# First cross-attention of a decoder: context buffers of their own, weight casts on ScalarE, low parts on VectorE

## The chip, the core and the metric

One core of a Trainium2 chip runs the whole kernel in one launch. The metric is the device time of that launch in microseconds (us); less is better. The engines are TensorE (PE; its weight loads are listed as PEld), VectorE (DVE), ScalarE (ACT), GpSimd (POOL) and SyncE (SP), which here only issues transfers. Each has an instruction queue of its own that runs in order, and they meet at semaphores.

## What is computed

Two decoder layers over 16 sequences of 112 tokens with 256 features, and a context of 375 rows for each. Each layer is self-attention, cross-attention on the context and a mixture-of-experts stage. The change touches the cross-attention of the first layer:

```python
x = x + _L0_attn_ref(_layernorm(x), w_qkv, w_proj, b_proj)
x = x + _L0_xattn_ref(ctx_1024, _layernorm(x), mask, ...)
# in _L0_xattn_ref(x, latents, mask, ...): 16 heads of 64, INNER = 1024
xn = layernorm(x, ln_x_g, ln_x_b)
ln = layernorm(latents, ln_l_g, ln_l_b)
q = (ln @ Wq).reshape(b, m, h, d)
kv = concatenate([xn @ Wkv, ln @ Wkv], axis=1)      # 375 + 112 keys
qn, kn = rmsnorm(q, qn_g) * scale, rmsnorm(k, kn_g)
sim = where(padded_mask, einsum(qn, kn), max_neg)
out = einsum(softmax(sim), v).reshape(b, m, h * d) @ Wout + bout
```

## The kernel before

All five engines run hand-written programs, stage by stage: first self-attention, first cross-attention, router, experts, and the same three for the second layer. X (112 x 16 x 256) stays in SBUF. One large buffer, the arena, holds the working tiles of all stages; the carvers (the functions `t(...)` from line 183 on) lay a stage's tiles over those of the stage before. Another, `weights`, does the same for weights.

**Products of the cross-attention.** Activations and weights are each split into a rounded high part and a low part (the number minus its high part), and a projection is the sum of three products: high by high, high by low, low by high. `cross0_project` (line 1779, products at line 1797) does one half of 512 columns with six products. Per batch there are 18 halves, p = 0 and 1 for q, 2 to 9 for k, 10 to 17 for v. The weights' high parts, `c0_q_hi` (2048 elements a partition) and `c0_kv_hi` (4096), lie over buffers of the self-attention; their low parts are written over the weights themselves. They are made once: the casts on VectorE (lines 1111 and 1112, in its `cross0`), the subtractions on GpSimd (line 747, in its `cross0`).

**A batch's way in.** SP loads the context and the mask (`load_context`, line 538, into `c0_ctx` and `c0_mask_in`, two sets). VectorE takes the statistics of context and latents (`cross0_stats`, part "stats", lines 994 to 1003); GpSimd raises the variances to -1/2 (`cross0_deviations`, lines 686, 687 and 691); VectorE normalizes the latents (1006 to 1015), the context ("context", line 1019, three instructions) and the latents again ("latents", 1029); TensorE transposes all of it (`cross0_context`, helper at line 1663); ScalarE writes it to `c0_xnT` with gain and offset (`cross0_context`, line 1499); VectorE casts that to the high part ("high", line 1024); GpSimd subtracts to get the low part (`cross0_low`, line 699). Then projections may start. For the first batch these steps stand one behind the other ahead of the batch loop.

**The batch loop** (`unrolled_cycles`) is written out by hand: a cycle has 16 steps in which a batch's projections overlap with the softmax of the batch before and the way in of the batch after. In the opening cycle only the first batch's projections and the second batch's way in are there. In it, per half p below 10: ScalarE squares and keeps the product (1531, 1532), VectorE sums the squares (1074, 1077), GpSimd raises to -1/2 (714) and multiplies (720), TensorE transposes (1663), ScalarE keeps that (1546, 1548). GpSimd's order in a cycle begins with the deviations of the batch after.

**The handover.** SP waits for the last two outputs of the self-attention (`at_x`) before it issues the first context loads, as `c0_ctx` and the masks lie over attention's buffers. GpSimd waits for the same and then writes six pads and four copies of pads (`c0_pads`, lines 731 to 741). VectorE waits for the pads, makes `c0_gain` (1109), casts both weights, and begins the first batch's statistics when its loads are there. GpSimd computes the deviations, subtracts both weights (`c0_w_split`) and then does the first low part. TensorE transposes the first batch and waits for both subtractions.

Of the kernel before, what the change touches and what calls it, by code (L numbers as in the profile page):

```python
# [7 lines left out]
F32 = mybir.dt.float32  # L8
# [3 lines left out]
ALU = mybir.AluOpType  # L12
# [3 lines left out]
B, L, D = 16, 112, 256  # L16
S2 = 375
H, DH = 16, 16
DX = 64
INNER = H * DX  # L20
KC = D // 128
HALF = B // 2
CT, CTR = 3, S2 // 3
KEYS = 488
# [52 lines left out]
def decoder(nc, a, const, out):  # L77

    with ExitStack() as ctx:
# [28 lines left out]
        def ready(name, s, n, k=None):  # L108
            return reached(name, s, n, k, 0)
# [87 lines left out]
        at_neg, at_sum, at_inv = [t(L, H) for _ in two], [t(L, H) for _ in two], [t(L, H) for _ in two]  # L197
        at_bias_rows = t(H, 2 * L - 1)
        at_oT, at_y = [t(128, H // GR, L) for _ in two], [t(L, D) for _ in two]

        f0_w1, f0_w2 = [t(128, KC, F0) for _ in two], [t(128, FC, D) for _ in two]
        f0_in, f0_inT = [t(128, 2, W) for _ in range(4)], [t(128, KC, TILE) for _ in two]
# [15 lines left out]
        c0_q_hi = carver(c0_rounded_q, KC * INNER)(128, KC, INNER)  # L218
        c0_q_lo, c0_kv_lo = tw(128, KC, INNER), tw(128, KC, 2 * INNER)
        c0_xnT_hi.append(tw(128, KC, KEYS))  # L220
        c0_ctx = [t(CTR, CT, D) for _ in two]
        c0_mask_in = [t(L, 96) for _ in two]
        c0_mask = [t(L, KEYS) for _ in two]
# [2 lines left out]
        c0_sq = [t(KR, INNER // 2) for _ in two]  # L226
        c0_raw, c0_kn = ([t(KR, INNER // 2) for _ in range(3)] for _ in range(2))
        c0_ms, c0_unit_rs = [t(KR, H // 2) for _ in range(3)], [t(KR, H // 2) for _ in range(3)]
        c0_qT = [t(128, H // 2, L) for _ in two]
        c0_kT = [t(128, H // 2, KEYS) for _ in two]  # L230

        c0_V0, c0_V1 = t(KR, KCH, INNER // 2), [t(KR, KCH, INNER // 2) for _ in two]
        c0_P = [t(L, KEYS) for _ in two]
        c0_PT = [t(KR, KCH * L) for _ in range(4)]
# [111 lines left out]
        def unrolled_cycles(cycle):  # L346

            order = [(b % 2, b // 2) for b in range(B)]
            for b in range(-1, B + 1):
                done, now, coming, later = (order[i] if 0 <= i < B else None for i in (b - 1, b, b + 1, b + 2))  # L350
                cycle(now, done, coming, later)
# [134 lines left out]
        def _(sp):  # L486
# [45 lines left out]
            sp.dma_start(relbias[:], skewed).then_inc(relbias_loaded, 16)  # L532


            for s in two:
                sp.wait_ge(*ready("at_x", s, HALF - 1))

            def load_context(s, n):
                b = n * 2 + s

# [100 lines left out]
        def _(gp):  # L641
# [84 lines left out]

            def cross0():
                for s in two:
                    gp.wait_ge(*ready("at_x", s, HALF - 1))

                for s in two:
                    gp.memset(c0_xnT[s][:, :, KEYS - 1:KEYS], 0.0).then_inc(c0_pads, 1)
                    gp.memset(c0_mask[s][:, S2:KEYS - 1], 0.0).then_inc(c0_pads, 1)
                    gp.memset(c0_mask[s][:, KEYS - 1:KEYS], MASKED).then_inc(c0_pads, 1)
                gp.wait_ge(c0_pads, 6)
                pad = slice(KEYS - 1, KEYS)
                for s in two:
                    gp.tensor_copy(c0_xnT_hi[s][:, :, pad], c0_xnT[s][:, :, pad]).then_inc(c0_pads, 1)
                gp.wait_ge(c0_pads, 8)
                for s in two:  # L740
                    gp.tensor_copy(c0_xnT_lo[s][:, :, pad], c0_xnT_hi[s][:, :, pad].bitcast(F32)).then_inc(c0_pads, 1)
                for part in ("rows", "latents"):
                    cross0_deviations((0, 0), part)

                for at, (low, whole, high) in enumerate(((c0_q_lo, c0_q, c0_q_hi), (c0_kv_lo, c0_kv, c0_kv_hi))):
                    gp.wait_ge(c0_w_hi, at + 1)
                    gp.tensor_tensor(low, whole, high.bitcast(F32), ALU.subtract).then_inc(c0_w_split, 1)
                cross0_low((0, 0))
                unrolled_cycles(cross0_cycle)

# [86 lines left out]
        def _(v):  # L837
# [265 lines left out]
            def cross0():  # L1103
                for s in two:
                    v.wait_ge(*ready("at_x", s, HALF - 1))
                v.wait_ge(c0_pads, 10)
                v.wait_ge(loaded["c0"], 16 * C0_LOADS)

                v.scalar_tensor_tensor(c0_gain, c0_gq, XSCALE, c0_gk, ALU.mult, ALU.mult).then_inc(c0_gain_ready, 1)
                v.wait_ge(c0_gain_ready, 1)  # L1110
                v.tensor_copy(c0_q_hi, c0_q).then_inc(c0_w_hi, 1)
                v.tensor_copy(c0_kv_hi, c0_kv).then_inc(c0_w_hi, 1)
                for part in ("stats", "normalize", "context", "latents", "high"):
                    cross0_stats((0, 0), part)
                unrolled_cycles(cross0_cycle)

            def router():
# [318 lines left out]
        def _(act):  # L1436
# [56 lines left out]
            def cross0_context(later):  # L1493

                s, n = later
                act.wait_ge(*ready("c0_xnT_psum", s, n))
                for c in range(KC):
                    for lo, hi, gain, offset in ((0, S2, c0_gx, c0_bx), (S2, S2 + L, c0_gl, c0_bl)):
                        ins = act.activation(c0_xnT[s][:, c, lo:hi], bank[6 + c][:, lo:hi], ACT.Identity,
                                             bias=offset[:, c:c + 1], scale=gain[:, c:c + 1])  # L1500
                ins.then_inc(sems["c0_xnT_ready"][s], 1)
# [50 lines left out]

            def cross0():
                act.wait_ge(c0_gain_ready, 1)
                cross0_context((0, 0))
                unrolled_cycles(cross0_cycle)

# [103 lines left out]
        def _(pe):  # L1661
# [115 lines left out]
            def cross0_project(coming, done, p):  # L1777

                s, n = coming
                kind, rows, j, half = C0_HALF[p]  # L1780
                if p == 0:
                    pe.wait_ge(*ready("c0_xnT_split", s, n))

                if p < 2:
                    pe.wait_ge(*before("c0_half_kept", s, n, C0_HALVES - 1 + p))
                elif p == C0_OUT_SEQ + 1:
                    if done:
                        pe.wait_ge(*ready("c0_y_ready", *done))
                else:
                    pe.wait_ge(*ready("c0_half_kept", s, n, p if p == C0_OUT_SEQ else p - 1))  # L1790
                at, high, low = (S2, c0_q_hi, c0_q_lo) if kind == "q" else (j * KR, c0_kv_hi, c0_kv_lo)
                col = (INNER if kind == "v" else 0) + half * 512

                parts = [(x, w, c) for c in range(KC) for x, w in
                         ((c0_xnT_hi[s], high), (c0_xnT_hi[s], low), (c0_xnT_lo[s], high))]
                for i, (x, w, c) in enumerate(parts):
                    ins = pe.matmul(bank[c0_bank(coming, p)][0:rows, :], x[:, c, at:at + rows], w[:, c, col:col + 512],  # L1797
                                    start=i == 0, stop=i == len(parts) - 1)
                ins.then_inc(sems["c0_unit_psum"][s], 1)
# [94 lines left out]
            def cross0():  # L1894

                for s in two:
                    pe.wait_ge(*ready("at_x", s, HALF - 1))
                pe.wait_ge(c0_pads, 10)
                pe.wait_ge(loaded["c0"], 16 * C0_LOADS)
                cross0_context((0, 0))  # L1900
                pe.wait_ge(c0_w_split, 2)
                unrolled_cycles(cross0_cycle)

            def router():
# [275 lines left out]
```

## Time and profile before

| | |
|---|---|
| median of three runs | 2487.13 us (2483.59 to 2488.01) |
| time of the profiled execution | 2481.85 us |
| its span, first to last instruction | 2480.0 us |
| busy: TensorE, VectorE, ScalarE, GpSimd | 2153.6 (87%), 1347.9 (54%), 1222.2 (49%), 795.4 (32%) us |
| mean granted TensorE clock | 0.952 |
| moved by DMA in the slices 62 to 124, 124 to 186 and 186 to 248 us | 26, 0 and 15 GB/s |
| first cross-attention, from the first context load to the start of the router | 221.9 to about 1245 us |

Positions such as "255.85" are microseconds from the start of the span. A row of a timeline gives start, duration, engine, line of the kernel, operation, output <- input with shapes, and in brackets the idle time of the engine in front of it with what ended it. Instructions that differ only in position are merged, with xN behind them. A granted clock of 1.00 is 2.4 GHz, one of 0.50 is 1.2 GHz.

### The profile page before, as it was taken

How to read it: one execution, taken by the hardware profiler on the slowest of the kernel's cores; microseconds unless marked ns; L12 is line 12 of the kernel's file. 1: busy time of each engine (PE TensorE's matmuls, PEld its weight loads, DVE VectorE, ACT ScalarE, POOL GpSimd, SP SyncE). 2: the span in 40 equal slices, each digit the busy share in tenths (PEclk: the TensorE clock that was granted, in tenths of full speed). 3: DMA queues.
4: the chain of work that ended last, by engine and by line, in shares of the span. 5: the costliest groups of instructions: out<-in, count | busy, mean ns of one | idle time of the engine just before them, and what ended most of it. 6: DMA issues, size and time to landing. Idle time of an engine off the chain costs nothing.

```text
span 2480.0 us, 45321 instructions
## 1 busy us (share of the span) xinstructions
PE 2153.6 (87%) x14858; PEld 1478.5 (60%) x14858; DVE 1347.9 (54%) x4359; ACT 1222.2 (49%) x4238; POOL 795.4 (32%) x709
## 2 busy tenths in 40 slices
PE   5884899999999999999841999977876999999898
PEld 3553677777777777777531888865554555554343
DVE  3665455555555555565451000007884767676576
ACT  4773555555555555555410221116773767767211
POOL 2334655555544555554025121223332000000000
PEclk9997899999999999999955999998998999999899
DMA  9100000000000000000017666640000000000000
GB/s 227 26 0 15 8 8 8 8 8 8 8 8 8 8 8 8 9 7 1 1 26 215 196 182 191 180 113 1 0 0 26 15 18 12 19 12 1 6 11 13
DMA packets 83608, 100.46 MB, mean 41 GB/s; under 512 B 10402, under 2 KB 76292, under 8 KB 83204
## 3 DMA queue, kind: packets, MB, share of 16 engines
q1 hardware_dynamic: 75876, 89.32, 12.2%
q0 software_dynamic: 7584, 9.21, 2.2%
q8 instruction: 87, 1.43, 0.2%
q14 instruction: 61, 0.50, 0.1%
HBM read 84.04 MB, written 20.02 MB: 42 GB/s over the span
## 4 chain that ended last, share of the span: by engine, by line
PE 61%; issue 22%; DVE 6%; ACT 5%; POOL 3%; DMA 1%; DVEq 0%; SPq 0%; POOLq 0%; ACTq 0%
PE bank L1797 17%; PE bank L1663 10%; PE bank L1950 6%; PE bank L1963 6%; PE bank L1823 5%; PE bank L1886 5%; PE bank L2100 5%; ACT arena L1450 3%; PE bank L1753 2%; PE bank L1809 2%; DVE arena L870 2%; POOL sorted_rows L777 1%; PE bank L1842 1%; PE bank L1676 1%; PE bank L2122 1%
## 5 line engine op out<-in xcount | busy, mean ns | idle before, releaser
L1663 PE MATMUL bank<-ident,arena 112*122 112x112 f32 (+5 forms) x3172 | 427.9, 269 | 231.7 <-DMA arena<-sorted_rows 53.8
L1663 PEld LDWEIGHTS bank<-ident,arena 112*122 112x122 f32 (+5 forms) x3172 | 350.0, 140 | 378.2 <-issue 155.1
L1509 ACT ACTIVATE arena<-arena 112x488 f32<-112x488 f32 x256 | 180.7, 706 | 346.6 <-DVE arena L1056 346.6
L1604 ACT ACTIVATE arena<-bank,arena 125x112 f32<-125x112 f32 x768 | 264.3, 393 | 122.7 <-DVE arena L1310 122.6
L1797 PE MATMUL bank<-c_rounded 128*122 128x512 f32 x768 | 291.2, 409 | 7.3 <-DVE X L1098 7.3
L714 POOL TENSOR_TENSOR arena<-arena,power 122x8 f32<-122x8 f32 (+1 forms) x160 | 262.0, 1637 | 109.0 <-DVE arena L1077 105.9
L1056 DVE CUSTOM_DVE_ANT_0 arena<-bank,arena 112x488 f32<-112x488 f32 x256 | 169.3, 661 | 192.2 <-PE bank L1823 191.7
L1084 DVE COPY arena<-bank 122x448 f32<-122x448 f32 x256 | 160.4, 627 | 189.9 <-PE bank L1663 189.2
L1450 ACT ACTIVATE arena<-arena 112x112 f32<-112x112 f32 x512 | 192.6, 381 | 78.8 <-DVE arena L870 78.8
L669 POOL TENSOR_TENSOR arena<-arena 112x448 f32<-112x448 f32 x128 | 120.5, 941 | 257.7 <-DVE arena L878 257.6
L1227 DVE TENSOR_SCALAR arena<-bank,arena 128x256 f32<-128x256 f32 x42 | 18.4, 481 | 328.4 <-PE bank L1963 328.4
L1797 PEld LDWEIGHTS bank<-c_rounded 128*122 128x122 f32 x768 | 141.1, 184 | 79.6 <-issue 25.6
L1604 ACT ACTIVATION_READ_ACCUMULATOR arena<-bank,arena 125x1 f32 x768 | 186.0, 246 | 0.0
L720 POOL TENSOR_TENSOR arena<-arena 122x512 f32<-122x512 f32 (+1 forms) x160 | 169.0, 1056 | 27.7 <-POOL arena L714 22.8
L2054 PE MATMUL bank<-arena 128*125 128x448 f32 x384 | 176.4, 557 | 1.3 <-issue 1.2
L1583 ACT ACTIVATE arena<-bank 128x512 f32<-128x512 f32 x84 | 50.3, 598 | 228.6 <-PE bank L1950 228.6
L1950 PE MATMUL bank<-arena 128*128 128x256 f32 x672 | 150.8, 382 | 1.5 <-issue 0.8
L1963 PE MATMUL bank<-arena 128*128 128x256 f32 x672 | 148.9, 378 | 0.0
L790 POOL DMA_INDIRECT token_sums<-arena x42 | 65.0, 1548 | 248.5 <-DVE arena L1227 242.1
L1310 DVE TENSOR_REDUCE arena<-bank 125x4 f32<-125x448 f32 x192 | 119.3, 622 | 46.5 <-PE bank L2054 43.0
L1950 PEld LDWEIGHTS bank<-arena 128*128 128x128 f32 x672 | 128.5, 191 | 20.6 <-issue 2.1
L1823 PE MATMUL bank<-arena 64*112 64x488 f32 x512 | 137.7, 615 | 0.0
(220 smaller groups left out, 4073.6 us busy)
## 6 DMA issues: line engine op xcount, KB each, us to landing
arena<-in_L_ffn_w SPq DMA_DIRECT2D x42, 1024.0 KB, 5.1
arena<-in_ctx SPq DMA_DIRECT2D x32, 375.0 KB
sorted_rows<-const_blank_rows SPq DMA_DIRECT2D x1, 5418.0 KB, 32.5
arena<-sorted_rows SPq DMA_DIRECT2D x21, 258.0 KB, 5.1
weights<-in_L_xattn_Wkv SPq DMA_DIRECT2D x1, 2048.0 KB, 13.8
weights<-in_L_ffn_We SPq DMA_DIRECT2D x2, 1024.0 KB
X<-in_x SPq DMA_DIRECT2D x1, 1792.0 KB, 10.0
token_sums<-X SPq DMA_DIRECT2D x1, 1792.0 KB, 16.9
```

The lines of the kernel that those rows point to most:

```text
L714: gp.tensor_tensor(c0_unit_rs[i][0:rows, :], c0_ms[i][0:rows, :], power[0:rows, 0:8], ALU.pow)\
L720: gp.tensor_tensor(c0_kn[i][0:rows, :].rearrange("p (h d) -> p h d", d=DX), c0_raw[i][0:rows, :].rearrange("p (h d) -> p h d", d=DX), c0_u ...
L1056: v.tensor_tensor_reduce(c0_P[h % 2], bank[h % 2][0:L, 0:KEYS], c0_mask[s], -1.0, HUGE, ALU.add, ALU.min, c0_neg[s][:, h:h + 1])\
L1450: ins = act.activation(at_P[s][:, h, :], at_P[s][:, h, :], ACT.Exp, bias=at_neg[s][:, h:h + 1], scale=-1.0, accum_out=at_sum[s][:, h:h + 1])
L1509: act.activation(c0_P[h % 2], c0_P[h % 2], ACT.Exp, bias=c0_neg[s][:, h:h + 1], scale=-1.0, accum_out=c0_sum[s][:, h:h + 1]).then_inc(sems ...
L1604: ins = act.activation(c1_P[c][:, j, g * L:(g + 1) * L], bank[u % 4][0:CTR, g * L:(g + 1) * L], ACT.Exp, bias=c1_neg[:, c, at:at + 1], acc ...
L1663: return pe.transpose(dst, src, ident[0:rows, 0:rows])
L1797: ins = pe.matmul(bank[c0_bank(coming, p)][0:rows, :], x[:, c, at:at + rows], w[:, c, col:col + 512], start=i == 0, stop=i == len(parts) - 1)
L1823: pe.matmul(bank[half][0:L, 0:KEYS], c0_qT[s][rows, h // 2, :], c0_kT[s][rows, h // 2, :], start=True, stop=True).then_inc(sems["c0_score_ ...
L1950: ins = pe.matmul(bank[j][:, f % 2 * TILE:(f % 2 + 1) * TILE], f0_w1[s][:, c, f * 128:(f + 1) * 128], f0_inT[s][:, c, :], start=c == 0, st ...
L1963: ins = pe.matmul(bank[5 + s][:, half * D:(half + 1) * D], f0_hT[s][:, f, half * 128:(half + 1) * 128], f0_w2[s][:, f, :], start=f == 0, s ...
L2054: pe.matmul(bank[u % 4][0:CTR, 0:GR * L], c1_kT[s][:, c, j * CTR:(j + 1) * CTR], c1_qT[s][:, c, :], start=True, stop=True).then_inc(sems[" ...
```

## The change

Four edits. (1) The tiles of the arena are laid out anew: `c0_qT` and `c0_kT` move to where `c0_ctx` was, over attention's buffers, and `c0_ctx` with all behind it starts at element 16785, behind the last of attention's tiles. SP's wait for the self-attention in front of the context loads goes. (2) GpSimd writes the four mask pads ahead of its wait for the self-attention. (3) The weights' casts go from VectorE to ScalarE, in three pieces of 2048 elements (q, and the k and the v columns), ahead of the first context eviction. (4) The subtractions go from GpSimd to VectorE, in the same three pieces: q in front of the first high part, k and v behind it and ahead of the batch loop. TensorE waits for one piece ahead of the loop, for the second at p = 2 and for the third at p = 10 of every batch.

```diff
@@ -197,6 +197,7 @@
         at_neg, at_sum, at_inv = [t(L, H) for _ in two], [t(L, H) for _ in two], [t(L, H) for _ in two]
         at_bias_rows = t(H, 2 * L - 1)
         at_oT, at_y = [t(128, H // GR, L) for _ in two], [t(L, D) for _ in two]
+        ATTENTION = 16785
 
         f0_w1, f0_w2 = [t(128, KC, F0) for _ in two], [t(128, FC, D) for _ in two]
         f0_in, f0_inT = [t(128, 2, W) for _ in range(4)], [t(128, KC, TILE) for _ in two]
@@ -218,6 +219,9 @@
         c0_q_hi = carver(c0_rounded_q, KC * INNER)(128, KC, INNER)
         c0_q_lo, c0_kv_lo = tw(128, KC, INNER), tw(128, KC, 2 * INNER)
         c0_xnT_hi.append(tw(128, KC, KEYS))
+        c0_qT = [t(128, H // 2, L) for _ in two]
+        c0_kT = [t(128, H // 2, KEYS) for _ in two]
+        t(128, ATTENTION - C0_ROUNDED - H // 2 * 2 * (L + KEYS))
         c0_ctx = [t(CTR, CT, D) for _ in two]
         c0_mask_in = [t(L, 96) for _ in two]
         c0_mask = [t(L, KEYS) for _ in two]
@@ -226,9 +230,6 @@
         c0_sq = [t(KR, INNER // 2) for _ in two]
         c0_raw, c0_kn = ([t(KR, INNER // 2) for _ in range(3)] for _ in range(2))
         c0_ms, c0_unit_rs = [t(KR, H // 2) for _ in range(3)], [t(KR, H // 2) for _ in range(3)]
-        c0_qT = [t(128, H // 2, L) for _ in two]
-        c0_kT = [t(128, H // 2, KEYS) for _ in two]
-
         c0_V0, c0_V1 = t(KR, KCH, INNER // 2), [t(KR, KCH, INNER // 2) for _ in two]
         c0_P = [t(L, KEYS) for _ in two]
         c0_PT = [t(KR, KCH * L) for _ in range(4)]
@@ -532,9 +533,6 @@
             sp.dma_start(relbias[:], skewed).then_inc(relbias_loaded, 16)
 
 
-            for s in two:
-                sp.wait_ge(*ready("at_x", s, HALF - 1))
-
             def load_context(s, n):
                 b = n * 2 + s
 
@@ -726,12 +724,12 @@
 
             def cross0():
                 for s in two:
-                    gp.wait_ge(*ready("at_x", s, HALF - 1))
-
-                for s in two:
-                    gp.memset(c0_xnT[s][:, :, KEYS - 1:KEYS], 0.0).then_inc(c0_pads, 1)
                     gp.memset(c0_mask[s][:, S2:KEYS - 1], 0.0).then_inc(c0_pads, 1)
                     gp.memset(c0_mask[s][:, KEYS - 1:KEYS], MASKED).then_inc(c0_pads, 1)
+                for s in two:
+                    gp.wait_ge(*ready("at_x", s, HALF - 1))
+                for s in two:
+                    gp.memset(c0_xnT[s][:, :, KEYS - 1:KEYS], 0.0).then_inc(c0_pads, 1)
                 gp.wait_ge(c0_pads, 6)
                 pad = slice(KEYS - 1, KEYS)
                 for s in two:
@@ -742,9 +740,6 @@
                 for part in ("rows", "latents"):
                     cross0_deviations((0, 0), part)
 
-                for at, (low, whole, high) in enumerate(((c0_q_lo, c0_q, c0_q_hi), (c0_kv_lo, c0_kv, c0_kv_hi))):
-                    gp.wait_ge(c0_w_hi, at + 1)
-                    gp.tensor_tensor(low, whole, high.bitcast(F32), ALU.subtract).then_inc(c0_w_split, 1)
                 cross0_low((0, 0))
                 unrolled_cycles(cross0_cycle)
 
@@ -1108,10 +1103,15 @@
 
                 v.scalar_tensor_tensor(c0_gain, c0_gq, XSCALE, c0_gk, ALU.mult, ALU.mult).then_inc(c0_gain_ready, 1)
                 v.wait_ge(c0_gain_ready, 1)
-                v.tensor_copy(c0_q_hi, c0_q).then_inc(c0_w_hi, 1)
-                v.tensor_copy(c0_kv_hi, c0_kv).then_inc(c0_w_hi, 1)
-                for part in ("stats", "normalize", "context", "latents", "high"):
+                for part in ("stats", "normalize", "context", "latents"):
                     cross0_stats((0, 0), part)
+                v.wait_ge(c0_w_hi, 1)
+                v.tensor_tensor(c0_q_lo, c0_q, c0_q_hi.bitcast(F32), ALU.subtract).then_inc(c0_w_split, 1)
+                cross0_stats((0, 0), "high")
+                for at, cols in enumerate((slice(0, INNER), slice(INNER, 2 * INNER))):
+                    v.wait_ge(c0_w_hi, at + 2)
+                    v.tensor_tensor(c0_kv_lo[:, :, cols], c0_kv[:, :, cols], c0_kv_hi[:, :, cols].bitcast(F32),
+                                    ALU.subtract).then_inc(c0_w_split, 1)
                 unrolled_cycles(cross0_cycle)
 
             def router():
@@ -1552,6 +1552,9 @@
 
             def cross0():
                 act.wait_ge(c0_gain_ready, 1)
+                act.copy(c0_q_hi, c0_q).then_inc(c0_w_hi, 1)
+                for cols in (slice(0, INNER), slice(INNER, 2 * INNER)):
+                    act.copy(c0_kv_hi[:, :, cols], c0_kv[:, :, cols]).then_inc(c0_w_hi, 1)
                 cross0_context((0, 0))
                 unrolled_cycles(cross0_cycle)
 
@@ -1780,6 +1783,8 @@
                 kind, rows, j, half = C0_HALF[p]
                 if p == 0:
                     pe.wait_ge(*ready("c0_xnT_split", s, n))
+                if p in (QK_HALVES - 2 * KCH, QK_HALVES):
+                    pe.wait_ge(c0_w_split, 2 + (p == QK_HALVES))
 
                 if p < 2:
                     pe.wait_ge(*before("c0_half_kept", s, n, C0_HALVES - 1 + p))
@@ -1898,7 +1903,7 @@
                 pe.wait_ge(c0_pads, 10)
                 pe.wait_ge(loaded["c0"], 16 * C0_LOADS)
                 cross0_context((0, 0))
-                pe.wait_ge(c0_w_split, 2)
+                pe.wait_ge(c0_w_split, 1)
                 unrolled_cycles(cross0_cycle)
 
             def router():
```

## Rows read from the trace of the kernel before

**Rows 1.** Busy time by stretches: start:end and length, engines' busy time (instructions), granted clock, DMA.

```profile
222.50:248.00 25.50, 0.00 (x0) 0.00 (x0) 20.89 (x20) 0.00 (x0) 15.60 (x8) 0.50 0.12 34
...
272.00:277.00 5.00, 4.55 (x15) 3.85 (x16) 0.24 (x1) 1.93 (x4) 4.66 (x5) 0.50 0.02 3
```

**Rows 2.** Chain of waits at the handover: start, duration, what ended last.

```profile
220.90 0.44 DVE X L942
...
222.50 6.29 DMA arena<-in_mask_BxS_bf
```

**Rows 3.** Timeline of VectorE at the handover.

```profile
223.13 0.16 DVE L1109 SCALAR_TENSOR_TENSOR arena<-weights 128x1 f32<-128x1 f32 x1 [1.80 <-POOL c_rounded L741]
...
228.81 1.08 DVE L994 BATCH_NORM_STATS2 arena<-arena 125x6 f32<-125x256 f32 x3 [2.06 <-DMA arena<-in_mask_BxS_bf]
...
232.50 0.42 DVE L1006 TENSOR_SCALAR arena<-X,arena 112x256 f32<-112x256 f32 x1 [1.50 <-POOL arena L687]
...
233.80 14.51 DVE L1019 TENSOR_SCALAR arena<-arena 125x256 f32<-125x256 f32 x3
...
252.77 0.67 DVE L1024 CAST c_rounded<-arena 128x974 fp32r<-128x974 f32 x1 [4.13 <-ACT arena L1499]
```

**Rows 4.** Timeline of VectorE in other stages (attention, steady batches, router, second attention).

```profile
213.77 0.43 DVE L942 TENSOR_TENSOR X<-X,arena 112x256 f32<-112x256 f32 x1
...
432.69 1.05 DVE L1019 TENSOR_SCALAR arena<-arena 125x256 f32<-125x256 f32 x3
...
1247.76 0.41 DVE L1131 TENSOR_SCALAR arena<-X,arena 112x256 f32 x1
1248.08 0.41 DVE L1134 TENSOR_SCALAR arena<-X,arena  x1
...
1676.49 0.69 DVE L906 TENSOR_TENSOR arena<-arena,rope_cos 112x512 f32<-112x512 f32 x1
...
1686.78 0.90 DVE L906 TENSOR_TENSOR arena<-arena,rope_cos 112x512 f32<-112x512 f32 x1
```

**Rows 5.** Timeline of GpSimd at the handover and in the opening cycle.

```profile
222.72 0.19 POOL L741 CAST c_rounded<-c_rounded_weights 128x2 fp32r<-128x2 f32 x1
...
234.59 4.49 POOL L747 TENSOR_TENSOR c_rounded_weights<-weights,c_rounded_q 128x2048 fp32r<-128x2048 f32 x1
239.04 8.80 POOL L747 TENSOR_TENSOR c_rounded_weights<-weights,c_rounded 128x4096 fp32r<-128x4096 f32 x1
253.51 2.24 POOL L699 TENSOR_TENSOR c_rounded<-arena,c_rounded 128x974 fp32r<-128x974 f32 x1 [5.68 <-DVE c_rounded L1024]
...
260.37 1.65 POOL L714 TENSOR_TENSOR arena<-arena,power 112x8 f32<-112x8 f32 x1 [3.08 <-DVE arena L1077]
...
271.35 1.04 POOL L720 TENSOR_TENSOR arena<-arena 122x512 f32<-122x512 f32 x1 [0.17 <-POOL arena L714]
```

**Rows 6.** Timeline of TensorE at the handover.

```profile
248.89 1.86 PE L1663 MATMUL bank<-ident,arena 125*128 125x125 f32 x8 [28.48 <-DVE arena L1029]
255.85 0.74 PE L1797 MATMUL bank<-c_rounded_q,c_rounded 128*112 128x512 f32 x1 [5.11 <-issue]
```

**Rows 7.** Timeline of ScalarE, at the handover and (last row) in the router stage.

```profile
250.85 1.89 ACT L1499 ACTIVATE arena<-bank,weights 128x375 f32<-128x375 f32 x4 [32.48 <-PE bank L1663]
...
259.26 0.58 ACT L1532 COPY arena<-bank 112x512 f32<-112x512 f32 x1
...
1293.95 3.61 ACT L1571 COPY arena<-arena 112x4096 f32<-112x4096 f32 x1 [1.07 <-DVE arena L1161]
```

**Rows 8.** Timeline of GpSimd in the router and in the second attention.

```profile
1247.87 0.71 POOL L755 TENSOR_TENSOR arena<-arena,power 112x1 f32<-112x1 f32 x1 [0.37 <-DVE arena L1128]
...
1287.26 0.55 POOL L755 TENSOR_TENSOR arena<-arena,power 112x1 f32<-112x1 f32 x1 [4.17 <-DVE arena L1128]
...
1686.19 0.94 POOL L669 TENSOR_TENSOR arena<-arena 112x448 f32<-112x448 f32 x1 [14.72 <-DVE arena L878]
1687.09 1.00 POOL L660 TENSOR_TENSOR arena<-arena,power 112x1 f32<-112x1 f32 x1
```

More of the change, by code:

```diff
@@ L728, in cross0 @@
                 for s in two:
+                    gp.memset(c0_mask[s][:, S2:KEYS - 1], 0.0).then_inc(c0_pads, 1)
+                    gp.memset(c0_mask[s][:, KEYS - 1:KEYS], MASKED).then_inc(c0_pads, 1)
+                for s in two:
                     gp.wait_ge(*ready("at_x", s, HALF - 1))
@@ L732, in cross0 @@
                     gp.memset(c0_xnT[s][:, :, KEYS - 1:KEYS], 0.0).then_inc(c0_pads, 1)
-                    gp.memset(c0_mask[s][:, S2:KEYS - 1], 0.0).then_inc(c0_pads, 1)
-                    gp.memset(c0_mask[s][:, KEYS - 1:KEYS], MASKED).then_inc(c0_pads, 1)
                 gp.wait_ge(c0_pads, 6)
```

## The prediction

> **What bounds the kernel now.** I read four views in this order: the engines' busy time by stretches, the chain of waits, the timelines of the engines around the handover from the first self-attention to the first cross-attention, and then timelines from elsewhere that hold a price the handover does not show.
>
> The stretches [rows 1]: from 222.5 to 248 us TensorE does nothing at all, with a granted clock of 0.50 (1.2 of its two levels, 1.2 and 2.4 GHz), while VectorE and GpSimd are busy. TensorE is busy for most of the rest of the span, so this hole is time that the end pays for directly. Its last work before is attention's projection, its first real work after it the first projection, p = 0, at 255.85.
>
> The chain [rows 2] says who holds it. The last attention output is written at 221.3, and only then does the sync queue issue the first context loads; the last of the transfers on which the statistics wait takes 6.29, to 228.79. VectorE has done its two casts by then and still shows 2.06 idle for that DMA in front of the statistics at 228.81 [rows 3].
>
> The second half of the hole is in VectorE's row at 233.80: three normalizations of 125x256 take 14.51 [rows 3], where the same three take 1.05 in a steady batch [rows 4]. What runs beside them is GpSimd's pair of weight subtractions, 4.49 and 8.80, from 234.59 to 247.84 [rows 5]. The long normalization ends just behind them. So 14.51 - 1.05 = 13.46 of the chain is VectorE waiting for GpSimd to let go of something that both need.
>
> From the end of that the chain is: transposes (248.89) [rows 6], context eviction on ScalarE (250.85) [rows 7], cast to the high part (252.77) [rows 3], low part on GpSimd (253.51, 2.24) [rows 5], p = 0 at 255.85 [rows 6]. Then the opening cycle is held by GpSimd: from 260.37 to 272.39 it runs four powers, four multiplications and one small power (nine instructions, the first and the last are shown) without a pause above 0.2 [rows 5], and TensorE waits for the last of them.
>
> **The change, part by part.** All sums are on the time axis of the profiled execution.
>
> *Context loads and pads.* SP no longer waits for attention, and the new buffers lie behind attention's. The four loads (two contexts, two masks) go out behind the relative-bias load, more than 100 us early; no other instruction of SP's queue is passed, and the third load waits for the same two semaphores as now. The loads cost nothing: the profile's slices show 26 and 0 GB/s between 62 and 186 us, and if that cover were gone the price is the 6.29 of now. The four mask memsets on GpSimd move ahead of its wait into idle time. Six memsets and four copies run from about 221.45 to 222.91 now [rows 5]; I take 0.4 for four memsets, between 0 and 0.5. VectorE's first instruction comes at 222.73 instead of 223.13 and, with the casts gone from its queue, the statistics 0.19 behind it, at 222.92. That is 5.89 before 228.81.
>
> *Casts on ScalarE.* Three pieces of 2048 elements per partition. The nearest rows are SBUF-to-SBUF copies of 4096 elements at 3.61 and a PSUM copy of 512 at 0.58 [rows 7]: slope 0.845 ns an element, 1.88 a piece. From below bound: VectorE's speed, about 1.2 (two elements at once, as its own cast of 974 in 0.67 [rows 3]); from above: GpSimd's 4.49 for an operation of this size [rows 5]. I take 1.88, the same engine's price. From 222.9 the three end at 228.5. Behind them in ScalarE's order stands the context eviction, due at 250.85 - 19.35 = 231.5. Hidden, with 3.0 to spare.
>
> *Subtractions on VectorE.* An SBUF-only two-input operation takes 0.43 for 256 elements and 0.69 for 512 [rows 4]: 1.02 to 1.05 ns an element, 2.3 a piece; upper bound GpSimd's 4.49, lower bound 2.0. The q piece runs from about 229.3 to 231.6, under transposes and eviction, and VectorE is next needed for the high part at 252.77 - 19.35 = 233.42. Hidden. GpSimd no longer subtracts while the normalizations run, so the 13.46 falls out.
>
> First subtotal: 5.89 + 13.46 = 19.35; p = 0 would start at 236.50.
>
> *The contested port, given back.* The k piece follows the cast directly: an instruction of VectorE starts some 0.09 before the one in front ends (1248.08 against 1247.76 + 0.41 [rows 4]). So it starts at 234.0, ahead of GpSimd's low part, which arrives at 253.51 - 19.35 = 234.16. Do the two exclude each other? Rows of the second attention say yes: a two-input VectorE operation takes 0.90 in place of 0.69 when it starts inside a GpSimd multiplication [rows 4, 8], and the GpSimd power that starts inside that operation takes 1.00 in place of 0.55 [rows 8]. So the low part waits for the k piece, to about 236.25: 2.1 lost, p = 0 at 238.6. The Trainium skill (SBUF — State Buffer, "Who interferes with whom") speaks against this placing: a VectorE instruction with two SBUF inputs and a GpSimd instruction that reads SBUF take one lock for a whole instruction, and the later one fully blocks; by that rule the sum is the one taken here, and without it the first rival's. The 14.51 row agrees.
>
> *Who goes next.* The v piece is then waiting while GpSimd waits too. Near 1248 a GpSimd power that arrives in the first of two adjoining VectorE operations takes 0.71 in place of 0.55 [rows 4, 8]: it got in behind the first of them and did not wait for both. So I let GpSimd in: low part 236.25 to 238.45, v piece 238.4 to 240.65. Next on VectorE are the second batch's statistics: 228.81 to 231.00 in the rows, 2.2, so to 242.8; GpSimd's powers for them take 1.50 with their semaphores [rows 3]; these stand ahead of the opening cycle's powers in GpSimd's order. The first of those starts at 244.35. Counted from p = 0 alone it would be due at 238.6 + (260.37 - 255.85) = 243.1. So 1.2 more is lost, and as GpSimd runs without a pause from there to the point where TensorE waits, all of it reaches the end.
>
> *The waits on TensorE.* p = 0 needs the q piece (231.6), p = 2 the k piece (236.3, before p = 0 starts), p = 10 the v piece (240.65, ten halves of six products later). They cost nothing; cover gone, each would cost what its piece is late.
>
> **Sum:** 19.35 - 2.1 - 1.2 = 16.0. Everything behind the opening cycle keeps its order and shifts. The profiled execution's 2481.85 (span 2480.0) becomes 2465.8. It lies 5.3 below the median of the three runs, so the median goes from 2487.13 to 2471.1. This measurement can tell about 0.2%, 5 us, from no change.
>
> **Rivals.**
> 1. The port is not contested by these pieces. VectorE ends at 240.6, GpSimd's powers at 242.1: the first power of the cycle comes 18.2 early, 2468.9. For it: one-element powers are weak evidence on long operations. Against: the 0.90 row.
> 2. GpSimd is shut out of both pieces, as VectorE was kept out between GpSimd's two subtractions, which adjoin at 239.08 [rows 5]. Low part from 238.4, p = 0 at 240.75, no further loss at the powers: 15.1 gained, 2472.0. Against it: the power near 1248.
> 3. A new operation is dearer. At 4.49 a cast, ScalarE ends at 236.4, 4.9 after the eviction is due: 11.1 gained, 2476.0. At 4.49 a subtraction the q piece ends 0.3 late and k and v take 2.2 more each: 11.3, about the same.
> 4. The normalization's stall has another cause that stays (the change does not do what it says). Then 5.89 - 3.3 = 2.6 is left, 2484.5, no difference that can be told. Against: it ends with the second subtraction.
> 5. Slower: ScalarE's casts become the bound, with the eviction queued behind them. It is no gain from 222.9 + 3c = 231.5 + 16.0 on, c = 8.2 a piece; at 10 a piece it is 5.4 slower, 2492.5. Four times the copy's row; nothing in the profile speaks for it.
>
> The clock moves all of these by a little: in 272 to 277 TensorE is busy 4.55 at 0.50 [rows 1], after it had waited for GpSimd's run. At the higher level that work is about 2.3 shorter; where the drop falls after a 16 us shift I cannot say, so 2 either way.
>
> **How the numbers follow.** Forecast 0.60; rival 1 0.15; rival 2 0.15; rival 3 0.05; rival 4 0.03; rival 5 0.02. Faster by over 0.2%: 0.60 + 0.15 + 0.15 + 0.05 = 0.95; within: 0.03; slower: 0.02. The range: below, rival 1 with the clock's 2 and half the spread of three runs, 2466; above, rival 3's bound, which takes in rival 2 with the clock's 2, 2476.
>
> **What would show it.** Right: statistics within 0.3 of VectorE's first instruction near 222.9; three normalizations at about 1.05; three ScalarE copies near 1.9 ending before the transposes do; the k piece near 2.3 and GpSimd's low part at about 4.3 by the profile instead of 2.24; p = 0 near 238.6 and the cycle's first power near 244.3. The low part at 2.24 with a 2.3 k piece beside it would be rival 1, at 6.5 rival 2. Wrong: a statistics row that still waits for a DMA, a ScalarE copy above 3, a normalization above 2, or an opening cycle whose stretch between p = 0 and TensorE's last wait for GpSimd grows by over 3.

## The result, and the profile after

The changed kernel takes 2463.47 us (median of ten runs, 2459.22 to 2474.82), the kernel before 2487.57 in ten runs beside them: a ratio of 0.9913, 95% interval 0.9895 to 0.9932. That is 24.1 us less where 16 were forecast, and below the range. The profiled execution took 2459.22, with a span of 2457.4, 22.6 below the span of before.

The handover on VectorE after the change, its timeline:

```profile
220.50 0.43 DVE L937 TENSOR_TENSOR X<-X,arena 112x256 f32<-112x256 f32 x1
222.53 0.16 DVE L1104 SCALAR_TENSOR_TENSOR arena<-weights 128x1 f32<-128x1 f32 x1 [1.60 <-POOL c_rounded L739]
222.73 1.08 DVE L989 BATCH_NORM_STATS2 arena<-arena 125x6 f32<-125x256 f32 x3
...
227.72 1.05 DVE L1014 TENSOR_SCALAR arena<-arena 125x256 f32<-125x256 f32 x3
...
229.01 2.28 DVE L1109 TENSOR_TENSOR c_rounded_weights<-weights,c_rounded_q 128x2048 fp32r<-128x2048 f32 x1
233.17 0.67 DVE L1019 CAST c_rounded<-arena 128x974 fp32r<-128x974 f32 x1 [1.88 <-ACT arena L1499]
233.75 6.53 DVE L1113 TENSOR_TENSOR c_rounded_weights<-weights,c_rounded 128x2048 fp32r<-128x2048 f32 x2
240.20 1.06 DVE L989 BATCH_NORM_STATS2 arena<-arena 125x6 f32<-125x256 f32 x3
```

Against [rows 3] of the kernel before, the statistics follow the first instruction at once and wait for no DMA, and the normalizations are back at 1.05 from 14.51. New is the last but one row: the k and v pieces, 2.3 each if alone, take 6.53 together. GpSimd's timeline says what happened in between:

```profile
233.91 4.21 POOL L697 TENSOR_TENSOR c_rounded<-arena,c_rounded 128x974 fp32r<-128x974 f32 x1 [5.38 <-DVE c_rounded L1019]
...
243.82 1.65 POOL L712 TENSOR_TENSOR arena<-arena,power 112x8 f32<-112x8 f32 x1
...
254.69 1.04 POOL L718 TENSOR_TENSOR arena<-arena 122x512 f32<-122x512 f32 x1 [0.17 <-PE bank L1666]
```

The low part takes 4.21 in place of 2.24 [rows 5]: it waits for the k piece, gets in, and the v piece waits for it. The casts on ScalarE and TensorE's two landmarks, in their timelines:

```profile
222.73 1.90 ACT L1555 CAST c_rounded_q<-weights 128x2048 fp32r<-128x2048 f32 x1 [4.75 <-DVE arena L1104]
224.53 3.69 ACT L1557 CAST c_rounded<-weights 128x2048 fp32r<-128x2048 f32 x2
231.25 1.89 ACT L1499 ACTIVATE arena<-bank,weights 128x375 f32<-128x375 f32 x4 [3.02 <-PE bank L1666]
```

```profile
229.35 1.86 PE L1666 MATMUL bank<-ident,arena 125*128 125x125 f32 x8 [9.34 <-DVE arena L1024]
238.23 0.74 PE L1802 MATMUL bank<-c_rounded_q,c_rounded 128*112 128x512 f32 x1 [7.02 <-issue]
```

The casts end 3.0 before the eviction behind them may start. From here on positions are counted from the end of the last attention output (221.33 before, 220.93 here). Before, p = 0 stands at +34.5 and the first power of the opening cycle at +39.0; after, at +17.3 and +22.9.

Where the 22.6 between the two spans lie, added up along these landmarks:

| stretch | before | after | difference |
|---|---|---|---|
| start to the last attention output | 221.33 | 220.93 | -0.40 |
| from there to the first power | 39.04 | 22.89 | -16.15 |
| from there to an early product of the router | 989.20 | 988.28 | -0.92 |
| from there to the end | 1230.45 | 1225.31 | -5.14 |

The changed work is in the second line; only the early loads and four memsets have moved into the first, and in the third TensorE has two more waits a batch, which it finds met. The last line holds the same instructions in the same order. It differs most at the start of the last stage. Between the first and the fourth group of GpSimd's powers there, the same 39 products on TensorE in both, the busy times by stretches (columns as in [rows 1]) are, for the kernel before, then for the changed one:

```profile
2312.46:2335.64 23.18, 18.55 (x39) 8.00 (x40) 11.85 (x38) 2.98 (x10) 1.64 (x3) 0.66 0.00 1
```

```profile
2292.18:2313.03 20.85, 16.20 (x39) 6.89 (x40) 11.86 (x38) 2.99 (x10) 1.65 (x3) 0.75 0.00 1
```

VectorE, ScalarE and GpSimd are busy for as long in both. TensorE needs 18.55 for its products at a granted clock of 0.66 and 16.20 at 0.75, and the stretch is 2.33 shorter. So the theory to test (A) was: the handover is worth the 16 that were forecast, and the rest is where TensorE's clock happened to fall. The rival (B): the later stages are faster in every execution, by the new layout or otherwise.

### The profile page after: what moved, and what is told of

It reads as the page before. It is cut to its first block, busy times and chain, and to the rows that moved or that the text cites. A ratio compares the mean times of both kernels' runs of the same rounds, so it can differ in the third digit from the quotient of the medians.

```text
span 2457.4 us, 45354 instructions
## 1 busy us (share of the span) xinstructions
PE 2145.9 (87%) x14858; PEld 1473.3 (60%) x14858; DVE 1339.5 (55%) x4360; ACT 1228.2 (50%) x4241; POOL 784.0 (32%) x707
## 4 chain that ended last, share of the span: by engine, by line
PE 61%; issue 22%; DVE 6%; ACT 5%; POOL 3%; DMA 1%; DVEq 0%; SPq 0%; POOLq 0%; ACTq 0%
PE bank L1802 17%; PE bank L1666 10%; PE bank L1955 6%; PE bank L1968 6%; PE bank L1828 5%; PE bank L1891 5%; PE bank L2105 5%; ACT arena L1450 3%; PE bank L1756 2%; PE bank L1814 2%; DVE arena L865 2%; POOL sorted_rows L772 1%; PE bank L1847 1%; PE bank L1679 1%; PE bank L2127 1%
```

## The experiments

**The changed kernel once more** (no edit).

> The changed kernel as it is. Positions are counted from the end of the last attention output. Theory A (the handover is worth 16 to 17.5, and what the medians show beyond that is TensorE's clock, which falls at other places in each execution): p = 0 at +17.3 and the first power of the opening cycle at +22.9, within 0.3; time 17 below the kernel before, with an interval that may miss 24; from the start of the router to the end the same instructions take some microseconds more or less than in the two traces so far (1230.2 before, 1225.8 after), and the difference lies in the stretches at 1.2 GHz. Rival B (the later stages are faster by about 5 in every execution): 22 to 24 below before, and router to end at about 1226 again.

Measured: p = 0 at +17.30, first power at +22.88, as in the first trace; but 1229.73 from the router to the end, 4.4 more, and 225.47 from the start to the last attention output, 4.5 more. The median was 2469.35, the ratio to the kernel before on the same chip 0.9942 (0.9921 to 0.9964), 14 below it; the interval holds A's 17 and leaves out 24. The same 39 products in this trace:

```profile
2300.16:2323.40 23.24, 18.62 (x39) 7.99 (x40) 11.84 (x38) 2.98 (x10) 1.65 (x3) 0.65 0.00 1
```

The changed kernel is as slow here as the kernel before, at about the same clock. B falls in its plain form. The 1230.2 and 1225.8 of the expectation were counted from the clock's fall at the router; the same product in all traces gives 1230.45 and 1225.31.

**The new layout alone.** The arena's tiles in the new places, everything else as before (the lines that leave the old places are not shown).

> The kernel before with the new layout of the arena alone; nothing else is moved. Theory A: p = 0 at +34.5, first power at +39.0, time of the kernel before within what the clock does (3 either way). Rival B, in the form that the layout speeds the later stages: about 5 below before.

```diff
+        c0_qT = [t(128, H // 2, L) for _ in two]
+        c0_kT = [t(128, H // 2, KEYS) for _ in two]
+        t(128, ATTENTION - C0_ROUNDED - H // 2 * 2 * (L + KEYS))
         c0_ctx = [t(CTR, CT, D) for _ in two]
```

Measured: +34.6 and +39.1, ratio 0.9994 (0.9983 to 1.0005), router to end 1227.51. The landmarks stay where they were, and the 5 that B wanted of the layout are outside the interval.

**The layout and the early loads.** SP's wait is gone as well; casts, subtractions and pads stay as before.

> The kernel before with the early loads alone, put into the old places in the arena only if these are free: here SP's wait is removed and the tiles lie where they lay, so the loads overwrite buffers of the self-attention while it runs.

The expectation describes another edit than the one that ran, and gives no numbers: the kernel had the new layout, so no buffer of the self-attention was overwritten. Measured: statistics at +5.34 in place of +7.48, p = 0 at +32.4, first power at +36.9, ratio 0.9986 (0.9970 to 1.0001). Alone the early loads take 2.1 off, the idle time for the DMA in [rows 3]: VectorE's casts then stand in front of the statistics.

**Loads late again**, in the changed kernel.

> The changed kernel with SP's wait for the self-attention put back in front of the context loads. By the prediction's first term: statistics at +7.5 in place of +1.8, p = 0 at +23.0, first power at +28.6; 5.7 above the changed kernel. Rival (the casts or subtractions would hold the statistics' successors anyway): under 3 above.

```diff
+            for s in two:
+                sp.wait_ge(*ready("at_x", s, HALF - 1))
```

VectorE's timeline:

```profile
229.03 1.08 DVE L991 BATCH_NORM_STATS2 arena<-arena 125x6 f32<-125x256 f32 x3 [5.78 <-DMA arena<-in_mask_BxS_bf]
```

Measured: statistics at +7.54, p = 0 at +23.05, first power at +28.63, all as expected; ratio 0.9956 (0.9941 to 0.9971), a median 3.9 above the changed kernel's on the same chip where 5.7 was expected. With nothing else in front of them the statistics wait 5.78 for the loads: the first term of the sum.

**Subtractions on GpSimd again**, in three pieces.

> The changed kernel with the three subtractions back on GpSimd, in the place they had, three pieces of 2048. By the prediction's second term: VectorE's third normalization waits through all three (about 13.3), p = 0 at +28.8, first power at +33.3, 10.4 above the changed kernel. If the 14.51 of before had another cause, the three normalizations take about 1.05 here and p = 0 follows GpSimd's last piece plus its low part, about +23.

```diff
-                v.tensor_tensor(c0_q_lo, c0_q, c0_q_hi.bitcast(F32), ALU.subtract).then_inc(c0_w_split, 1)
+                gp.tensor_tensor(c0_q_lo, c0_q, c0_q_hi.bitcast(F32), ALU.subtract).then_inc(c0_w_split, 1)
```

(not shown: the k and v pieces, moved likewise). VectorE's and GpSimd's timelines:

```profile
228.49 14.65 DVE L1020 TENSOR_SCALAR arena<-arena 125x256 f32<-125x256 f32 x3
```

```profile
229.27 4.49 POOL L744 TENSOR_TENSOR c_rounded_weights<-weights,c_rounded_q 128x2048 fp32r<-128x2048 f32 x1
233.72 8.94 POOL L747 TENSOR_TENSOR c_rounded_weights<-weights,c_rounded 128x2048 fp32r<-128x2048 f32 x2
```

Measured: p = 0 at +28.92, first power at +33.43, ratio 0.9948 (0.9931 to 0.9964). The 14.51 of before comes back as 14.65, through three adjoining GpSimd instructions, and ends just behind the last of them (242.66): the stall is the second term, and its cause is shown.

**Casts on VectorE again**, ahead of the statistics.

> The changed kernel with the three casts back on VectorE, ahead of the statistics. Casts in a row of about 3.4 on VectorE, so p = 0 at +20.7 and first power at +26.3, 3.4 above the changed kernel. If the casts were hidden before as well, no difference.

```diff
+                v.tensor_copy(c0_q_hi, c0_q).then_inc(c0_w_hi, 1)
+                for cols in (slice(0, INNER), slice(INNER, 2 * INNER)):
+                    v.tensor_copy(c0_kv_hi[:, :, cols], c0_kv[:, :, cols]).then_inc(c0_w_hi, 1)
```

(not shown: ScalarE's three copies, which go). Measured: p = 0 at +20.77, first power at +26.35, 3.5 later than in the changed kernel, as expected. The time is not: its median, 2462.25 (0.9918, 0.9899 to 0.9936), is below both of the changed kernel's (2463.47 and 2469.35). The chips were different ones, and six runs do not carry 3.5 us here. Its router to end was 1222.65, the least of all traces.

**Low part first.** The k piece is held until GpSimd is done.

> The changed kernel with the k piece held until GpSimd's first low part is done. Low part 2.24, p = 0 at +15.4 in place of +17.3; k and v then end 2.2 later, the second batch's statistics and with them the first power stay at about +23.0: time of the changed kernel within 1. If the time is held by p = 0 and not by the powers, it is 2 below the changed kernel.

```diff
+                v.wait_ge(*ready("c0_xnT_split", 0, 0))
                 for at, cols in enumerate((slice(0, INNER), slice(INNER, 2 * INNER))):
```

GpSimd's and VectorE's timelines:

```profile
239.41 2.23 POOL L697 TENSOR_TENSOR c_rounded<-arena,c_rounded 128x974 fp32r<-128x974 f32 x1 [5.38 <-DVE c_rounded L1019]
```

```profile
241.68 4.49 DVE L1114 TENSOR_TENSOR c_rounded_weights<-weights,c_rounded 128x2048 fp32r<-128x2048 f32 x2 [2.35 <-POOL c_rounded L697]
```

Measured: p = 0 at +15.31, first power at +23.28, ratio 0.9917 (0.9899 to 0.9934). Kept apart, the low part takes 2.23 and the two pieces 4.49, so the excess in the changed kernel (4.21 and 6.53) is the two engines waiting for each other, which the prediction calls the contested port. And p = 0 two microseconds earlier is worth nothing, as the opening cycle's powers come when the second batch's statistics let them: the first power even comes 0.4 later. Both are steps of the prediction's part on the port.

**Pieces reordered.** The k piece goes in front of the cast, where VectorE has 1.88 idle, the v piece behind the second batch's statistics, where GpSimd has only two small powers to do.

> The changed kernel with the k piece moved ahead of the high part's cast and the v piece moved behind the second batch's statistics. If the port is what holds GpSimd's low part back (4.21 in place of 2.24) and the two pieces what holds the second batch's statistics back: low part at 2.24, p = 0 at +15.6 in place of +17.3, first power at +20.1 in place of +22.9, so 2.8 below the changed kernel. If the low part is long for another reason, it stays at 4.2 and p = 0 moves by no more than the k piece's 0.4, later.

```diff
-                cross0_stats((0, 0), "high")
-                for at, cols in enumerate((slice(0, INNER), slice(INNER, 2 * INNER))):
...
+                subtract_kv(0)
+                cross0_stats((0, 0), "high")
...
+                    if coming == (0, 0) and h == 0:
+                        subtract_kv(1)
```

VectorE's and GpSimd's timelines:

```profile
230.87 2.29 DVE L1036 TENSOR_TENSOR c_rounded_weights<-weights,c_rounded 128x2048 fp32r<-128x2048 f32 x1
...
236.05 2.27 DVE L1036 TENSOR_TENSOR c_rounded_weights<-weights,c_rounded 128x2048 fp32r<-128x2048 f32 x1
```

```profile
233.81 2.24 POOL L697 TENSOR_TENSOR c_rounded<-arena,c_rounded 128x974 fp32r<-128x974 f32 x1 [5.62 <-DVE c_rounded L1019]
236.20 2.85 POOL L684 TENSOR_TENSOR arena<-arena,power 125x3 f32<-125x3 f32 x1 [0.16 <-DVE arena L998]
```

Measured: p = 0 at +15.57, first power at +20.09, so 2.8 less than the changed kernel, as expected; ratio 0.9920 (0.9901 to 0.9940). The wait is not gone but moved: the first of the two small powers takes 2.85 beside the v piece, 0.87 in the changed kernel. It costs nothing here, as GpSimd is idle for 1.09 behind the two.

**The same again**, beside the next one.

> The kernel with reordered pieces as it is, beside the last one on the same chip. p = 0 at +15.6, first power at +20.1, within 0.2. If TensorE's clock falls differently in each execution, the time to the last attention output (220.6 to 228.0 in ten traces) and from the router to the end (1222.7 to 1233.7) come out elsewhere in these limits than in the first trace of this kernel (220.6 and 1226.4); if the kernel sets them, they come out the same within 1.

Measured: +15.57 and +20.08; router to end 1233.01 where the first trace of this kernel had 1226.38; ratio 0.9923 (0.9908 to 0.9938). The handover repeats to 0.02, the unchanged stages differ by 6.6.

**Idle products on TensorE** through the handover, in the kernel with reordered pieces.

> The kernel with reordered pieces, with 44 idle products on TensorE ahead of the first batch's transposes and 24 behind them, into a bank that nothing reads there. If the clock's fall at the handover is what the opening cycle still pays: the granted clock stays at 2.4 GHz through it, transposes 1.0 in place of 1.86, p = 0 at +14.7 in place of +15.6, first power at +17.8 in place of +20.1, TensorE's last wait for GpSimd 2 to 3 earlier than +30.5. If the clock falls all the same, the idle products only delay: p = 0 at +15.6 to +18. Router to end stays somewhere between 1222 and 1234 either way, as in all traces so far.

```diff
+                busy(44)
                 cross0_context((0, 0))
+                busy(24)
                 pe.wait_ge(c0_w_split, 1)
```

Here `busy(n)` issues n products of the identity, 112x128, into a bank that is free. TensorE's timeline:

```profile
223.51 11.24 PE L1906 MATMUL bank<-ident 128*112 128x128 f32 x88 [2.58 <-POOL c_rounded L739]
234.59 1.01 PE L1671 MATMUL bank<-ident,arena 125*128 125x125 f32 x8
```

The profile lists each as two products; 44 took 11.24 and held the transposes up, so p = 0 came at +18.81, later than either expectation, and the first power at +22.2; ratio 0.9939 (0.9924 to 0.9955). The granted clock was 0.50 from 223.5 to 226.2, but back at 2.4 GHz by the transposes (1.01 in place of 1.86), so I sized them again:

> As the kernel with idle products, but 24 and 20 of them, since 44 took 11.24 (0.255 each) and held the transposes up by 4.3. If the clock stays at 2.4 GHz from soon after the attention on: transposes at +8.4 and about 1.0 long, p = 0 at +14.7, first power 3.4 behind it at +18.1, TensorE's last wait for GpSimd 13.6 behind p = 0 at +28.3; about 2 below the kernel with reordered pieces. If the clock falls before p = 0 all the same, the landmarks of that kernel stay: +15.6, +20.1, +30.5.

TensorE's timeline, and the busy times of 222 to 250 in this kernel and, below, in the second trace of the one without idle products:

```profile
223.38 7.13 PE L1906 MATMUL bank<-ident 128*112 128x128 f32 x48 [2.57 <-POOL c_rounded L739]
230.35 1.00 PE L1671 MATMUL bank<-ident,arena 125*128 125x125 f32 x8
231.19 4.53 PE L1906 MATMUL bank<-ident 128*112 128x128 f32 x40
237.30 0.45 PE L1807 MATMUL bank<-c_rounded_q,c_rounded 128*112 128x512 f32 x1 [1.58 <-issue]
```

```profile
222.00:250.00 28.00, 22.07 (x140) 19.17 (x140) 21.43 (x51) 13.48 (x19) 17.16 (x20) 0.94 0.00 1
```

```profile
222.00:250.00 28.00, 13.95 (x52) 10.52 (x52) 21.04 (x49) 13.04 (x18) 16.32 (x15) 0.70 0.00 0
```

Measured: p = 0 at +15.57, first power at +18.96, ratio 0.9905 (0.9887 to 0.9922), median 2455.26, the lowest of all. By the landmarks this is 1.1, half of what I expected; that the median lies 8.6 below the kernel without idle products (2463.83 on the same chip) is more than the landmarks show, and the two intervals overlap. The granted clock is 1.00 from 227 to 250.5, and the first power comes 3.4 behind p = 0 in place of 4.5, but the shorter transposes give nothing, as the low part still starts at +13.2: VectorE is in its q and k pieces until then.

**All traces side by side**, in microseconds. The second column and the fifth hold unchanged work in every kernel, but for the moved loads and memsets in the second. The last column is the part of the fifth in which TensorE's granted clock was 1.2 GHz, added up from the clock records of each trace:

| kernel | start to last attention output | p = 0 | first power | router to end | of it at 1.2 GHz |
|---|---|---|---|---|---|
| before | 221.33 | +34.53 | +39.04 | 1230.45 | 175.5 |
| layout alone | 227.95 | +34.61 | +39.12 | 1227.51 | 172.8 |
| layout, early loads | 222.48 | +32.38 | +36.89 | 1227.20 | 172.5 |
| subtractions on GpSimd | 221.69 | +28.92 | +33.43 | 1226.56 | 171.8 |
| loads late | 221.49 | +23.05 | +28.63 | 1233.69 | 182.3 |
| casts on VectorE | 222.24 | +20.77 | +26.35 | 1222.65 | 161.1 |
| low part first | 226.44 | +15.31 | +23.28 | 1229.60 | 174.9 |
| after | 220.93 | +17.30 | +22.89 | 1225.31 | 160.4 |
| after, again | 225.47 | +17.30 | +22.88 | 1229.73 | 175.0 |
| idle products, 44 and 24 | 221.85 | +18.81 | +22.20 | 1222.86 | 164.7 |
| pieces reordered | 220.57 | +15.57 | +20.09 | 1226.38 | 171.7 |
| pieces reordered, again | 220.93 | +15.57 | +20.08 | 1233.01 | 181.7 |
| idle products, 24 and 20 | 221.73 | +15.57 | +18.96 | 1230.16 | 175.3 |

Neither the second column nor the fifth follows the kernel: the one reaches over 7.4, the other over 11.0. They have different causes. In the second, three executions stand out, with 225.5 and more. All three have a stop of TensorE that the others lack, shown here in the second trace of the changed kernel:

```profile
64.72 1.13 PE L1666 MATMUL bank<-ident,arena 112*112 112x112 f32 x6 [0.45 <-DVE arena L927]
70.03 0.62 PE L1666 MATMUL bank<-ident,arena 112*112 112x112 f32 x2 [4.18 <-issue]
```

It is in the middle of a group of eight transposes, 4.18 long (5.27 with the layout alone, 3.90 with the low part first), and waits for no semaphore. As the layout alone has it too, and two traces of one kernel have it and have it not, the change doesn't make it. The DMA records say what comes late: in all thirteen traces the queue that the profile names "q8 instruction" brings 16 KB around this place. In the ten without the stop that transfer has ended at 56.9 to 64.0, ahead of these transposes; in the three with it it ends at 68.7 to 71.1, and TensorE goes on 1.2 to 1.4 behind it. So it looks as if TensorE waited there for its own instructions: the order of events fits in all thirteen, but no run changed it, and why the transfer is late stays open.

In the fifth column it is the clock: it follows the time at 1.2 GHz beside it, 1222.7 to 1225.3 for 160 to 165, 1226.4 to 1227.5 for 172 to 173, 1229.6 to 1230.5 for 175 and 1233.0 to 1233.7 for 182. The kernel before and the changed one, again, stand in the same group. The same four products of the last stage in TensorE's timeline, in the first and in the second trace of the changed kernel:

```profile
2303.89 1.12 PE L2127 MATMUL bank<-weights,arena 128*112 128x256 f32 x4
```

```profile
2312.30 2.05 PE L2127 MATMUL bank<-weights,arena 128*112 128x256 f32 x4
```

The granted clock there is 1.00 (2303.5 to 2306) and 0.50 (2312 to 2316). No wait stands in front of either; it is the product that is slower.

## Why the prediction was wrong

By its steps, all against the position of the last attention output:

- *Loads and pads.* 5.68 against 5.89: VectorE starts 0.2 earlier instead of 0.4. The loads cost nothing. Shown by putting the wait back.
- *Casts.* 1.90 for the first and 3.69 for the other two, against 1.88 each, hidden, 3.0 to spare as said.
- *Subtractions.* 2.28 the q piece against 2.3, hidden; the stall of 13.46 gone. Its cause is shown by its return on GpSimd; rival 4 falls.
- *The port.* Low part 4.21 against 4.3, GpSimd in between the pieces as said; p = 0 at +17.30 against +17.27 and the first power at +22.89 against +23.02. Rival 1 wanted 2.24 for the low part, rival 2 6.5; both fall. The Trainium skill's rule (SBUF — State Buffer, "Who interferes with whom"), that a VectorE instruction with two SBUF inputs contends with a GpSimd instruction that reads SBUF, held in every trace: the low part takes 4.21 or 4.22 where it starts inside such a subtraction, 2.23 to 2.26 elsewhere. The 14.51 row, which the prediction puts beside that rule, is no case of it, as a normalization has one tensor input; it shows only that the two engines can exclude each other.
- *Waits on TensorE.* Nothing, as said. From p = 0 to the multiplication that TensorE waits for last it is 17.5 in place of 16.5, below the 3 more that would have been a sign of being wrong.

So the handover gave 16.15 where 16.0 were forecast. That it is so close is in part luck: the loads gave 0.2 less, and the steps behind them 0.3 more. What is gained at the first power reaches the end, as the way from there to the router takes 988.3 to 990.5 in all thirteen traces.

**The step that failed is the clock's**: "The clock moves all of these by a little ... so 2 either way", together with "half the spread of three runs" in the range. The profiled execution was forecast at 2465.8 and took 2459.22; of the 6.6 between them 6.5 lie outside the handover, 5.1 of these behind the router. I priced the clock in one place, behind GpSimd's run. It moves unchanged stages far from the change: by up to 11.0 between executions of the same instructions behind the router, and a stop ahead of the change that I had no term for adds 3.9 to 5.3 in some. The changed kernel's sixteen executions, in both sets of runs, follow the granted clock's mean over the span: 2471.9 to 2475.0 at 0.953, 2465.5 to 2469.6 at 0.954 and 0.955, 2459.2 to 2464.5 at 0.957 to 0.961. The first set has a median of 0.9575, the second of 0.9545. Of the 10.5 by which the two comparisons differ, 5.9 are this, and 4.6 are the kernel before, 2487.57 beside the one and 2482.94 beside the other.

The range was too narrow for this. The ten runs of each kernel spread over 11 (before) and 16 (after) where the three that I had spread over 4.4. The kernel before alone had medians of 2487.57, 2482.94, 2482.20, 2480.96 and 2480.22 in the five sets of runs, 7.4 apart, the changed one 2463.47 and 2469.35, 5.9 apart; half of each together is 6.6, and the result lies 7.6 below the forecast's 2471.1. The lower end is also not the plain sum of what it names: 2468.9 less 2 and 2.2 is 2464.7, still above the result, and 2466 comes out only if the two are added as squares.

What stays open is how the 24.1 of this comparison splits. The two comparisons of the same pair give intervals of 0.9895 to 0.9932 and 0.9921 to 0.9964, which share 0.9921 to 0.9932: 17 to 20 below. The handover's 16.15 lies just under that. The 0.92 in the batch loop of the profiled pair is not a steady gain: in the second trace of the changed kernel that stretch takes 989.7, 0.5 more than before. That the rest of the 24.1 is the draw of executions is borne out for the changed kernel by the clocks above; for the kernel before, whose ten clocks in this comparison are not on record, it is argued from its other medians. A gain of one or two microseconds in the later stages could not be seen in all this.

## What to carry to other kernels

Compare two versions by landmarks ahead of and behind the changed work, on the time axis of its last unchanged event: here they repeat to 0.1 us while the whole time moves by ten. When two engines keep each other out and work is moved from one to the other, ask which instruction of the other engine then starts beside it, and put the long pieces where that engine waits anyway; that was worth 2.8 more. A few idle products that bring TensorE to 2.4 GHz before a dense stretch were worth 1.1, and must be sized by a trace, as too many cost more than they bring.

## What the runs showed of the hardware that was not expected

The turns are not the same for both sides: VectorE's normalization waited through three adjoining GpSimd instructions (14.65), while GpSimd got in between two adjoining VectorE subtractions (4.21, not 6.5). TensorE's clock falls at other places in each execution of one program: over the same 39 products of the last stage it was 0.75 and 0.65 in two traces of the changed kernel. A stop of 3.9 to 5.3 between 65.8 and 72.3 us is in three traces of thirteen, those in which a 16 KB transfer of instructions ends at 68.7 or later. A product of the 112x128 identity in f32 is listed as two and took 0.255 (11.24 for 44) with the beginning at the lower clock, 0.227 (4.53 for 20) at 2.4 GHz, when the transposes of 125x125 took 0.125 each.
